# Graph layers and attention: z split between GpSimd and VectorE, h in fp16 parts

## The chip, the cores and the metric

The kernel runs on one core of a Trainium2 chip. The metric is the time of one execution on the device in microseconds, as the median of several runs. The engines are named PE (TensorE), DVE (VectorE), ACT (ScalarE), POOL (GpSimd) and SP (SyncE, which here only issues DMAs).

## What is computed

Sixteen batches of 512 nodes with 128 features; `adj` holds small integers, and here only 0 and 1 occur. Both layers begin with a layer norm and a ReLU. The first is two graph convolutions, the second an attention over the neighbours.

```python
def conv(x, w_rel, w_root, b):
    out = jnp.einsum('bnd,de->bne', x, w_root) + b
    for r in range(R):
        agg = jnp.einsum('bij,bid->bjd', masks[r], x) / deg[r]
        out = out + jnp.einsum('bjd,de->bje', agg, w_rel[r])
    return out
h = jax.nn.elu(conv(encoded_spans, w_rel1, w_root1, b1))
h = jax.nn.elu(conv(h, w_rel2, w_root2, b2))
...
scores = jnp.where(adj == 1, e_0, NEG_INF)
...
alpha = jax.nn.softmax(scores, axis=-1)
return jnp.einsum('bij,bjd->bid', alpha, h)
...
h = jnp.maximum(_layernorm(x, axis=-1), 0.0)
x = x + _L0_gnn_ref(h, ...)
h = jnp.maximum(_layernorm(x, axis=-1), 0.0)
x = x + _L1_gnn_ref(h, adj, ...)
```

`e_0` is the leaky ReLU (slope 0.2) of (h · a_0) times h transposed. With adj of 0 and 1 only, one of the two relations (adj == 1) has edges and only e_0 is needed; the kernel has a second pass for other values, which doesn't run here.

## The kernel before

Each batch is four tiles (t = 0 to 3) of 128 nodes on the partitions. All five engines have an instruction stream of their own, written out by hand as a long list of calls such as `z1_of(5); prob_lo_of(4, 3)`. An engine works its list strictly in order, and semaphores between engines hold it where data is missing. Batches overlap: while batch b passes through the attention, b+1 and b+2 are in the convolutions.

A batch b goes like this. SP loads x and adj. DVE takes statistics (L586) and means and variances (L594, `mean_var1`), POOL makes rstd from them by a power (L292, L295) and z = (x − mean) · rstd in four 128x128 pieces (`z1_of`, L305). ACT takes the ReLU of z as `h_hi` (L404) and DVE the rest as `h_lo` (L602), so that two reduced-precision numbers stand for one of fp32. The mask `adj == 1` is written by DVE as fp32r ones and zeros (L578), 128x2048 in one instruction. PE transposes z (L907), sums the mask for the degrees (L917), aggregates (`agg1_of`, L898: four products with h_hi as weights, four with h_lo, the mask streamed through), multiplies by w_root1 (L937) and w_rel1 (L948), and later does the second convolution in the same way (L955, L898, L971 to L976). The result `x2_kept` gets its own statistics, rstd (L313, L316) and z2 (`z2_of`, L325, on POOL), of which ACT and DVE make `h3_hi` (L446) and `h3_lo` (L700). PE transposes both (L987) and multiplies them into scores in four products per tile (L997 to L1008). DVE combines and takes the row minimum (`min_of`, L731), `bias_of` (L741) prepares the shift. ACT takes the exponential twice (`exp_of`), in fp32 (`prob`, L476) and in fp16 (L482); the low part is their difference, `prob_lo_of` on POOL (L336). `prob_parts` has two buffers, so tile t+2 waits for the transpose of tile t. SP issues the transpose of both parts by DMA (L227), PE multiplies them with h3 (`value_of`, L1017 to L1022), DVE divides and adds (`out_of`, L749, L752), and SP stores. `z1` has two buffers and `z2` one. The profile joins names that differ in a digit: `z` is z1 or z2, `h_hi` and `h_lo` are those of both layers.

The weights come by DMAs that ACT issues first (L379 to L382), nine in all, and one semaphore counts them all.

Of the kernel before, what the change touches and what calls it, by code (L numbers as in the profile page):

```python
# [18 lines left out]
P_SHIFT = 15 * math.log(2.0)  # L19

# [9 lines left out]
def build(nc, x, adj, w_rel1, w_root1, b1, w_rel2, w_root2, b2, a_k, out):  # L30
# [16 lines left out]
    with ExitStack() as ctx:  # L47
# [35 lines left out]
        mean_var1 = ring("mean_var1", 2, [TILES, 2])  # L83
        var_eps1 = ring("var_eps1", 2, [TILES])
# [20 lines left out]
        mean_var2 = ring("mean_var2", 2, [TILES, 2])  # L105
        var_eps2 = ring("var_eps2", 2, [TILES])
# [37 lines left out]
        s_weights = sem("s_weights")  # L144
# [8 lines left out]
        s_rstd1, s_z1, s_hhi, s_hlo = sem("s_rstd1"), sem("s_z1"), sem("s_hhi"), sem("s_hlo")  # L153
        s_deg, s_degmax, s_invdeg = sem("s_deg"), sem("s_degmax"), sem("s_invdeg")
# [32 lines left out]

        def wait_alone(eng, s_held, *waits):
# [20 lines left out]
        def _(sp):  # L209
            def load_x(b):  # L210
                if b >= 4:
                    sp.wait_ge(s_q2, b - 3)
                    sp.wait_ge(s_z1, b - 3)
                sp.dma_start(x_in[b % 4][:], x_tiles[b]).then_inc(s_x[b % 4], 16)
# [28 lines left out]
            transpose_of(0, 0); transpose_of(0, 1); transpose_of(0, 2); load_adj(6, 0); load_adj(6, 1)  # L243
            load_x(6); load_adj(6, 2); load_adj(6, 3); transpose_of(0, 3); transpose_of(1, 0)
            transpose_of(1, 1); load_adj(7, 0); load_adj(7, 1); load_adj(7, 2); load_adj(7, 3); store(0)
            load_x(7); transpose_of(1, 2); transpose_of(1, 3); transpose_of(2, 0); transpose_of(2, 1)
            transpose_of(2, 2); transpose_of(2, 3); load_x(8); store(1); load_adj(8, 0); load_adj(8, 1)
            load_adj(8, 2); load_adj(8, 3); transpose_of(3, 0); transpose_of(3, 1); transpose_of(3, 2)
            load_x(9); load_adj(9, 0); load_adj(9, 1); load_adj(9, 2); load_adj(9, 3); transpose_of(3, 3)
            transpose_of(4, 0); transpose_of(4, 1); store(2); transpose_of(4, 2); transpose_of(4, 3); load_x(10)  # L250
            load_adj(10, 0); transpose_of(5, 0); load_adj(10, 1); load_adj(10, 2); load_adj(10, 3)
            transpose_of(5, 1); store(3); load_adj(11, 0); load_adj(11, 1); load_adj(11, 2); transpose_of(5, 2)
            load_adj(11, 3); store(4); load_x(11); transpose_of(5, 3); transpose_of(6, 0); transpose_of(6, 1)
            load_adj(12, 0); transpose_of(6, 2); load_x(12); load_adj(12, 1); load_adj(12, 2); load_adj(12, 3)
            transpose_of(6, 3); transpose_of(7, 0); transpose_of(7, 1); load_adj(13, 0); load_adj(13, 1)
            store(5); load_x(13); transpose_of(7, 2); transpose_of(7, 3); load_adj(13, 2); load_adj(13, 3)
# [26 lines left out]
        def _(pool):  # L283
# [14 lines left out]
            def z1_of(b):  # L298
# [5 lines left out]
                for t in range(TILES):  # L304
                    last = nc.gpsimd.tensor_scalar(z1[b % 2][:, t, :], x_in[b % 4][:, t, :],  # L305
                                                   mean_var1[b % 2][:, t, 0:1], rstd1[b % 2][:, t:t + 1],
                                                   ALU.subtract, ALU.mult)
                last.then_inc(s_z1, 1)

            def rstd2_of(b):  # L310

                pool.wait_ge(s_mv2, b + 1)
                nc.gpsimd.tensor_scalar(var_eps2[b % 2][:], mean_var2[b % 2][:, :, 1], LN_EPS,  # L313
# [5 lines left out]
            def z2_of(b):  # L319
# [4 lines left out]
                for t in range(TILES):  # L324
                    last = nc.gpsimd.tensor_scalar(z2[:, t, :], x2_kept[:, b, t, :],  # L325
                                                   mean_var2[b % 2][:, t, 0:1], rstd2[b % 2][:, t:t + 1],
                                                   ALU.subtract, ALU.mult)
# [11 lines left out]
            rstd1_of(0); z1_of(0); rstd1_of(1); z1_of(1); rstd1_of(2); rstd1_of(3); z1_of(2); z1_of(3)  # L339
            rstd2_of(0); z2_of(0); rstd1_of(4); z1_of(4); rstd2_of(1); prob_lo_of(0, 0); z2_of(1)  # L340
            prob_lo_of(0, 1); prob_lo_of(0, 2); rstd1_of(5); z1_of(5); prob_lo_of(0, 3); prob_lo_of(1, 0)
            rstd2_of(2); z2_of(2); prob_lo_of(1, 1); prob_lo_of(1, 2); rstd1_of(6); prob_lo_of(1, 3); z1_of(6)
            rstd2_of(3); z2_of(3); prob_lo_of(2, 0); prob_lo_of(2, 1); rstd1_of(7); prob_lo_of(2, 2)
            prob_lo_of(2, 3); z1_of(7); rstd2_of(4); z2_of(4); prob_lo_of(3, 0); prob_lo_of(3, 1); rstd1_of(8)
            prob_lo_of(3, 2); prob_lo_of(3, 3); z1_of(8); rstd2_of(5); prob_lo_of(4, 0); z2_of(5)
            prob_lo_of(4, 1); prob_lo_of(4, 2); rstd1_of(9); z1_of(9); prob_lo_of(4, 3); prob_lo_of(5, 0)
            rstd2_of(6); z2_of(6); prob_lo_of(5, 1); prob_lo_of(5, 2); rstd1_of(10); z1_of(10); prob_lo_of(5, 3)
            prob_lo_of(6, 0); rstd2_of(7); z2_of(7); rstd1_of(11); prob_lo_of(6, 1); prob_lo_of(6, 2)
# [812 lines left out]
```

## Time and profile before

| | us |
|---|---|
| median of 3 runs | 338.54 (337.28 to 340.24) |
| the profiled execution's own time | 334.0 |
| its span in the trace | 331.9 |

The profile is of one execution; the time of that execution is 2.1 us above its span. In a busy row the figures are the busy time, its share of the span and the number of instructions. The ends of matmuls are modelled and overlap, so their mean durations are longer than the distance between two of them. "idle before" is what the engine stood still just before these instructions, and the releaser is who ended it.

### The profile page before, as it was taken

What the parts mean: (1) busy time and instruction counts of PE and PEld (TensorE: products, weight loads), DVE (VectorE), ACT (ScalarE), POOL (GpSimd) and SP (SyncE); (2) the same over time, 40 slices, a digit from 0 to 9 for tenths busy, and PEclk for the clock granted to TensorE, in tenths of its full rate; (3) what the DMA queues carried; (4) which work ended last, traced back from release to release, by engine and by line L of the source; (5) the groups of instructions that cost most, each with busy time, mean ns of one, the idle gap of its engine ahead of it and who ended that gap; (6) DMA issues with size and microseconds to landing.
All of it is one profiled execution on the core that took longest, in us unless ns stands there. A gap on an engine that the chain in (4) does not pass through costs nothing.

```text
span 331.9 us, 7420 instructions
## 1 busy us (share of the span) xinstructions
PE 284.4 (86%) x2234; PEld 221.4 (67%) x2234; DVE 252.2 (76%) x836; ACT 230.5 (69%) x403; POOL 234.8 (71%) x263
## 2 busy tenths in 40 slices
PE   8578979799989896997999799899889898966852
PEld 7356656777858685784787678668668676844542
DVE  3675886688989895787879798689698887785452
ACT  2655266797779785776977795888677896676640
POOL 3798439786978687796877659599969556766250
PEclk9799999799999997999999999999999999989676
DMA  7947102475737657369619283685483364264445
GB/s 225 309 138 247 32 16 51 111 177 129 159 64 165 156 138 139 74 165 281 116 32 237 54 204 93 129 219 116 80 193 63 64 113 80 67 125 91 82 96 116
DMA packets 95036, 42.71 MB, mean 129 GB/s; under 512 B 69906, under 2 KB 86804, under 8 KB 94996
## 3 DMA queue, kind: packets, MB, share of 16 engines
q1 hardware_dynamic: 93696, 41.96, 53.5%
q10 hardware_dynamic: 1300, 0.27, 0.4%
q8 instruction: 19, 0.31, 0.4%
q14 instruction: 21, 0.17, 0.2%
HBM read 21.24 MB, written 4.19 MB: 77 GB/s over the span
## 4 chain that ended last, share of the span: by engine, by line
PE 24%; POOL 22%; DMA 13%; issue 12%; ACT 8%; SPq 4%; DVE 3%; POOLq 0%; DVEq 0%; ACTq 0%
DMA probT<-prob_parts 12%; POOL z L305 6%; POOL z L325 6%; POOL prob_parts L336 5%; PE gnn_b L898 3%; ACT prob_parts L482 3%; POOL rstd L316 2%; PE score_ps L1002 2%; PE gnn_b L974 2%; PE gnn_b L976 2%; PE score_ps L1004 2%; PE score_ps L1008 2%; PE value_ps L1017 2%; SPq L227 2%; ACT prob L476 2%
## 5 line engine op out<-in xcount | busy, mean ns | idle before, releaser
L336 POOL TENSOR_TENSOR prob_parts<-prob,prob_parts 128x512 f16<-128x512 f32 x64 | 77.4, 1214 | 54.9 <-ACT prob_parts L482 54.0
L305 POOL TENSOR_SCALAR z<-x_in,mean_var,rstd 128x128 f32<-128x128 f32 x64 | 62.1, 983 | 1.2 <-POOL rstd L295 1.2
L325 POOL TENSOR_SCALAR z<-x_kept,mean_var,rstd 128x128 f32<-128x128 f32 x64 | 51.5, 817 | 2.8 <-POOL rstd L316 2.8
L482 ACT ACTIVATE prob_parts<-score,exp_bias 128x512 f16<-128x512 f32 x64 | 45.8, 715 | 9.0 <-DMA probT<-prob_parts 8.7
L1017 PE MATMUL value_ps<-h_hi,probT 128*128 128x130 f16 x256 | 38.0, 228 | 14.5 <-DMA probT<-prob_parts 12.5
L731 DVE CUSTOM_DVE_ANT_0 score<-score_ps,t 128x512 f32<-128x512 f32 x64 | 42.9, 681 | 8.0 <-ACT t L468 7.9
L476 ACT ACTIVATE prob<-score,exp_bias 128x512 f32<-128x512 f32 x64 | 46.0, 718 | 1.2 <-DVE exp_bias L741 0.9
L468 ACT ACTIVATE t<-score_ps 128x512 f32<-128x512 f32 x64 | 36.6, 595 | 13.7 <-PE score_ps L1008 10.4
L1002 PE MATMUL score_ps<-h3T_hi,g3T_hi 128*128 128x512 f32 x64 | 38.7, 605 | 7.2 <-DVE h3T_lo L709 7.2
L1017 PEld LDWEIGHTS value_ps<-h_hi,probT 128*128 128x128 f16 x256 | 25.0, 100 | 23.1 <-DMA probT<-prob_parts 14.3
L1019 PE MATMUL value_ps<-h_lo,probT 128*128 128x130 f16 x256 | 37.7, 226 | 0.0
L412 ACT ACTIVATE unmask<-adj_in 128x1024 bf16<-128x1024 int32 x32 | 33.7, 1058 | 0.5 <-DMA adj_in<-in_adj 0.5
L1019 PEld LDWEIGHTS value_ps<-h_lo,probT 128*128 128x128 f16 x256 | 25.9, 101 | 1.1 <-issue 1.0
L1022 PE MATMUL value_ps<-h_hi,probT 128*128 128x130 f16 x256 | 26.6, 228 | 0.0
L1004 PE MATMUL score_ps<-h3T_lo,g3T_hi 128*128 128x512 f32 x64 | 26.5, 414 | 0.0
L446 ACT ACTIVATE h_hi<-z 128x512 f16<-128x512 f32 x16 | 10.1, 629 | 23.3 <-POOL z L325 22.5
L1008 PE MATMUL score_ps<-h3T_hi,g3T_lo 128*128 128x512 f32 x64 | 26.2, 409 | 0.0
L700 DVE SCALAR_TENSOR_TENSOR h_lo<-z,h_hi 128x512 f16<-128x512 f32 x16 | 14.1, 881 | 15.4 <-ACT h_hi L446 10.1
L997 PE MATMUL score_ps<-unmask,minus_away_ident 128*128 128x512 bf16 x64 | 25.5, 398 | 0.3 <-DVE row_min L731 0.3
L974 PE MATMUL gnn_b<-w_root_sb,y1T 128*128 128x128 f32 x128 | 25.2, 279 | 0.0
L976 PE MATMUL gnn_b<-w_rel_sb,agg2T 128*128 128x128 f32 x128 | 25.1, 278 | 0.0
L752 DVE SCALAR_TENSOR_TENSOR y_out<-value_ps,inv_sum,x_kept 128x128 f32<-128x128 f32 x64 | 22.5, 351 | 2.3
(99 smaller groups left out, 736.0 us busy)
## 6 DMA issues: line engine op xcount, KB each, us to landing
adj_in<-in_adj SPq DMA_DIRECT2D x64, 256.0 KB, 3.6
x_in<-in_x SPq DMA_DIRECT2D x16, 256.0 KB, 3.3
out<-y_out SPq DMA_DIRECT2D x16, 256.0 KB, 3.0
probT<-prob_parts SPq DMA_TRANSPOSE x64, 3.1
w_root_sb<-in_L_gnn_w_root ACTq DMA_DIRECT2D x2, 64.0 KB, 3.6
w_rel_sb<-in_L_gnn_w_rel ACTq DMA_DIRECT2D x2, 64.0 KB, 4.1
a_cols<-in_L_gnn_a ACTq DMA_DIRECT2D x4, 0.5 KB, 5.9
b_rows<-in_L_gnn_b ACTq DMA_DIRECT2D x2, 0.5 KB
```

The lines of the kernel that those rows point to most:

```text
L305: last = nc.gpsimd.tensor_scalar(z1[b % 2][:, t, :], x_in[b % 4][:, t, :], mean_var1[b % 2][:, t, 0:1], rstd1[b % 2][:, t:t + 1], ALU.subt ...
L325: last = nc.gpsimd.tensor_scalar(z2[:, t, :], x2_kept[:, b, t, :], mean_var2[b % 2][:, t, 0:1], rstd2[b % 2][:, t:t + 1], ALU.subtract, AL ...
L336: nc.gpsimd.tensor_tensor(prob_parts[t % 2][:, NODES:2 * NODES], prob[t % 2][:], prob_parts[t % 2][:, 0:NODES], ALU.subtract).then_inc(s_p ...
L412: nc.scalar.activation(unmask[b % 4][:, tiles, :], adj_in[b % 2][:, tiles, :], ACT.Exp, scale=-200.0, accum_out=zeros_ones[:, 2 * b + half ...
L468: nc.scalar.activation(t4[t % 2][:], score_ps[n % 3][:], ACT.Relu, scale=(1 - SLOPE) / SLOPE).then_inc(s_t4, 1)
L476: nc.scalar.activation(prob[t % 2][:], score[n % 3][:], ACT.Exp, scale=-1.0, bias=exp_bias[b % 2][:, t:t + 1]).then_inc(s_prob, 1)
L482: nc.scalar.activation(prob_parts[t % 2][:, 0:NODES], score[n % 3][:], ACT.Exp, scale=-1.0, bias=exp_bias[b % 2][:, t:t + 1]).then_inc(s_p ...
L731: nc.vector.tensor_tensor_reduce(out=score[n % 3][:], in0=score_ps[n % 3][:], in1=t4[t % 2][:], scale=-SLOPE, scalar=3e38, op0=ALU.add, op ...
L1002: nc.tensor.matmul(score_ps[n % 3][:], g3T_hi[b % 2][:, tiled(t)], h3T_hi[b % 2][:], start=False, stop=False)
L1004: nc.tensor.matmul(score_ps[n % 3][:], g3T_hi[b % 2][:, tiled(t)], h3T_lo[b % 2][:], start=False, stop=False)
L1017: nc.tensor.matmul(value_ps[t % 2][:, 0:VCOLS], probT[t][:, j, :], h3_hi[b % 2][:, j, :], start=(j == 0), stop=False)
L1019: nc.tensor.matmul(value_ps[t % 2][:, 0:VCOLS], probT[t][:, j, :], h3_lo[b % 2][:, j, :], start=False, stop=False)
```

## The change

- z1 and z2 are computed as (x + (−mean)) · rstd. POOL makes the negated mean in an instruction of its own ahead of each rstd (`neg_mean1`, `neg_mean2`).
- rstd1 is scaled by 4096, as rstd2 was, so z1 and h are 4096 times larger. `h_hi` and `h_lo` are fp16 instead of fp32r. The aggregate product reads the mask as fp16, every second number: the upper half of an fp32 one is 1.875 in fp16. w_root1 and w_rel1 are divided by 4096 and 1.875 · 4096 by DVE (`scale_w`), after all nine weight loads.
- z1 of batches 0 and 1, z2 of batches 0, 1, 14 and 15, and the low parts of tiles 56 to 63 (batches 14 and 15) are computed by DVE, with the same shapes.
- The lists of calls of all five engines stand in another order.

```diff
+Z1_ON_DVE = (0, 1,)
+Z2_ON_DVE = (0, 1, 14, 15,)
+LO_ON_DVE = (56, 57, 58, 59, 60, 61, 62, 63,)
...
-        h_hi = ring("h_hi", 2, [TILES, DIM], F32R)
-        h_lo = ring("h_lo", 2, [TILES, DIM], F32R)
+        h_hi = ring("h_hi", 2, [TILES, DIM], F16)
+        h_lo = ring("h_lo", 2, [TILES, DIM], F16)
...
             def rstd1_of(b):
                 pool.wait_ge(s_mv1, b + 1)
-                nc.gpsimd.tensor_scalar(var_eps1[b % 2][:], mean_var1[b % 2][:, :, 1], LN_EPS, None,
-                                        ALU.add).then_inc(s_vareps1, 1)
+                nc.gpsimd.tensor_scalar(neg_mean1[b % 2][:], mean_var1[b % 2][:, :, 0], -1.0, None, ALU.mult)
+                nc.gpsimd.tensor_scalar(var_eps1[b % 2][:], mean_var1[b % 2][:, :, 1], LN_EPS,
+                                        1.0 / (H_SCALE * H_SCALE), ALU.add, ALU.mult).then_inc(s_vareps1, 1)
...
                     last = nc.gpsimd.tensor_scalar(z1[b % 2][:, t, :], x_in[b % 4][:, t, :],
-                                                   mean_var1[b % 2][:, t, 0:1], rstd1[b % 2][:, t:t + 1],
-                                                   ALU.subtract, ALU.mult)
+                                                   neg_mean1[b % 2][:, t:t + 1], rstd1[b % 2][:, t:t + 1],
+                                                   ALU.add, ALU.mult)
...
+            def scale_w():
+                dve.wait_ge(s_weights, WEIGHTS * 16)
+                nc.vector.tensor_scalar(w_root1_sb[:], w_root1_sb[:], 1.0 / H_SCALE, None, ALU.mult)
+                nc.vector.tensor_scalar(w_rel1_sb[:], w_rel1_sb[:], 1.0 / (1.875 * H_SCALE), None,
+                                        ALU.mult).then_inc(s_wscaled, 1)
...
-                aggregate(gnn_a, (h_hi[b % 2], h_lo[b % 2]), mask[b % 4], s_agg1)
+                aggregate(gnn_a, (h_hi[b % 2], h_lo[b % 2]), mask[b % 4][:].bitcast(F16)[:, :, 1:2 * NODES:2], s_agg1)
```

On DVE, at the start of the program, these instructions of batch 0 stood between the first statistics and the first h_lo (`deg` and `inv_deg` are of batch 0 too):

```order
L586 BN_STATS stats<-x_in 128x6 x4
L594 BN_AGGR mean_var<-stats 128x2 x4
L578 TENSOR_SCALAR mask<-adj_in 128x2048
L586 BN_STATS stats<-x_in 128x6 x4
L611 TENSOR_SCALAR zeros_ones<-gnn_a 128x4
L613 TENSOR_SCALAR deg<-gnn_a 128x4
```

Now there are:

```order
L618 BN_STATS stats<-x_in 128x6 x4
L626 BN_AGGR mean_var<-stats 128x2 x4
L636 TENSOR_SCALAR z<-x_in,neg_mean,rstd 128x128 x4
L597 TENSOR_SCALAR w_root_sb<-w_root_sb 128x128
L598 TENSOR_SCALAR w_rel_sb<-w_rel_sb 128x128
L610 TENSOR_SCALAR mask<-adj_in 128x2048
L646 SCALAR_TENSOR_TENSOR h_lo<-z,h_hi 128x512
L618 BN_STATS stats<-x_in 128x6 x4
```

z and the two scalings of the weights have moved in ahead of the mask, and h_lo ahead of the statistics of batch 1.

On DVE near the end, h3_lo of batch 15 (`h_lo` here) followed a shift of the exponential and an output of batch 13, and the minimum over the scores of tile (14, 2) came next:

```order
L741 TENSOR_SCALAR exp_bias<-row_min 128x1
L749 RECIPROCAL inv_sum<-value_ps 128x1
L752 SCALAR_TENSOR_TENSOR y_out<-value_ps,inv_sum,x_kept 128x128
L700 SCALAR_TENSOR_TENSOR h_lo<-z,h_hi 128x4x128
L731 ISA score,row_min<-score_ps,t 128x512
```

Now, at the same place:

```order
L796 TENSOR_SCALAR exp_bias<-row_min 128x1
L745 TENSOR_SCALAR z<-x_kept,neg_mean,rstd 128x128 x4
L805 TENSOR_TENSOR prob_parts<-prob,prob_parts 128x512
L813 RECIPROCAL inv_sum<-value_ps 128x1
L816 SCALAR_TENSOR_TENSOR y_out<-value_ps,inv_sum,x_kept 128x128
L805 TENSOR_TENSOR prob_parts<-prob,prob_parts 128x512
L755 SCALAR_TENSOR_TENSOR h_lo<-z,h_hi 128x4x128
L786 ISA score,row_min<-score_ps,t 128x512
```

z2 of batch 15 and the low parts of tiles (14, 0) and (14, 1) have come in ahead of h3_lo and the minimum.

## Rows read from the trace of the kernel before

**Rows 1.** The page, part 1: busy us (share of span) x instructions.
```profile
PE 284.4 (86%) x2234; PEld 221.4 (67%) x2234; DVE 252.2 (76%) x836; ACT 230.5 (69%) x403; POOL 234.8 (71%) x263
```

**Rows 2.** Timeline of PE, bias product: start us, us taken, engine, line.
```profile
44.09 0.48 PE L971 MATMUL gnn_b<-b_parts,ones_r 128*128 128x512 f32 x1
...
260.95 0.47 PE L971 MATMUL gnn_b<-b_parts,ones_r 128*128 128x512 f32 x1
```

**Rows 3.** Stretches: length; busy PE, PEld, DVE, ACT, POOL; PEclk; DMA share; GB/s.
```profile
44.09:260.95 216.86, 198.48 (x1597) 155.38 (x1594) 177.29 (x593) 165.26 (x291) 170.66 (x190) 0.98 0.56 129
289.52:331.90 42.38, 25.98 (x212) 19.39 (x210) 21.86 (x76) 22.60 (x39) 18.49 (x18) 0.78 0.49 100
```

**Rows 4.** Waits of PE in the middle: us in total, times, longest.
```profile
PE value_ps L1017 <- DMA probT<-prob_parts: 7.4, 5, 2.9
PE gnn_a L987 <- issue: 7.4, 5, 2.6
```

**Rows 5.** The chain that ended last, middle stretch, shares by line.
```profile
by line: issue 13.6%; DMA probT<-prob_parts 13.3%; POOL z L305 9.9%; POOL z L325 8.5%; POOL prob_parts L336 5.1%; PE gnn_b L898 3.9%; ACT prob_parts L482 3.3%; POOL rstd L316 3.3%; DMA adj_in<-in_adj 2.3%; PE gnn_b L974 2.2%; PE gnn_b L976 
```

**Rows 6.** Waits, whole run, POOL and ACT.
```profile
POOL prob_parts L336 <- ACT prob_parts L482: 54.0, 31, 5.1
ACT h_hi L446 <- POOL z L325: 22.5, 13, 4.7
```

**Rows 7.** One line each: count, ns min/median/max, first and last start us.
```profile
L305 POOL TENSOR_SCALAR z<-x_in,mean_var,rstd x64: 788/801/2281, 7.2 to 252.0; 128x128 f32<-128x128 f32 x64
L325 POOL TENSOR_SCALAR z<-x_kept,mean_var,rstd x64: 790/799/1760, 39.0 to 301.3; 128x128 f32<-128x128 f32 x64
L292 POOL TENSOR_SCALAR var_eps<-mean_var x16: 229/274/1201, 5.7 to 243.4; 128x4 f32<-128x4 f32 x16
L313 POOL TENSOR_SCALAR var_eps<-mean_var x16: 195/196/198, 37.5 to 297.4; 128x4 f32<-128x4 f32 x16
```

**Rows 8.** The page, part 5: count | busy us, mean ns | idle before.
```profile
L305 POOL TENSOR_SCALAR z<-x_in,mean_var,rstd 128x128 f32<-128x128 f32 x64 | 62.1, 983 | 1.2 <-POOL rstd L295 1.2
L325 POOL TENSOR_SCALAR z<-x_kept,mean_var,rstd 128x128 f32<-128x128 f32 x64 | 51.5, 817 | 2.8 <-POOL rstd L316 2.8
```

**Rows 9.** Timeline of POOL at the start.
```profile
1.18 0.29 POOL L287 TENSOR_SCALAR_AFFINE_SELECT ident<-ident 128x128 f32<-128x128 f32 x1 [0.20 <-POOL ident L284]
...
7.24 4.18 POOL L305 TENSOR_SCALAR z<-x_in,mean_var,rstd 128x128 f32<-128x128 f32 x4 [0.18 <-POOL rstd L295]
...
22.02 9.70 POOL L305 TENSOR_SCALAR z<-x_in,mean_var,rstd 128x128 f32<-128x128 f32 x8
```

**Rows 10.** Pieces of the chain on PE: start us, us, what.
```profile
283.06 0.22 PE score_ps L997
283.27 0.23 PE score_ps L1002
```

**Rows 11.** Three lines of DVE, as in rows 7.
```profile
L563 DVE TENSOR_SCALAR b_parts<-b_rows x1: 219/219/219, 16.4 to 16.4; 128x128 fp32r<-128x128 f32 x1
L602 DVE SCALAR_TENSOR_TENSOR h_lo<-z,h_hi x16: 652/678/1066, 13.1 to 265.0; 128x512 fp32r<-128x512 f32 x16
L700 DVE SCALAR_TENSOR_TENSOR h_lo<-z,h_hi x16: 673/912/1497, 42.9 to 303.4; 128x512 f16<-128x512 f32 x16
```

**Rows 12.** Loads of a_cols, the last two of four.
```profile
L382 ACTq DMA_DIRECT2D a_cols<-in_L_gnn_a x2: 497/585/673, 4.1 to 4.8; - x2
...
DMA to landing us min/median/max: 6.1/6.6/7.2
```

**Rows 13.** Timeline of DVE, the first mask.
```profile
8.49 1.23 DVE L578 TENSOR_SCALAR mask<-adj_in 128x2048 fp32r<-128x2048 int32 x1 [2.90 <-DMA adj_in<-in_adj]
```

**Rows 14.** Timeline of POOL, z2 of batch 15.
```profile
298.94 3.14 POOL L325 TENSOR_SCALAR z<-x_kept,mean_var,rstd 128x128 f32<-128x128 f32 x4 [0.20 <-POOL rstd L316]
```

**Rows 15.** Pieces of the chain at the end, on POOL.
```profile
315.25 1.18 POOL prob_parts L336
...
320.62 1.17 POOL prob_parts L336
```

More of the change, by code:

```diff
@@ L83, in build @@
         mean_var1 = ring("mean_var1", 2, [TILES, 2])
+        neg_mean1 = ring("neg_mean1", 2, [TILES])
         var_eps1 = ring("var_eps1", 2, [TILES])
@@ L105, in build @@
         mean_var2 = ring("mean_var2", 2, [TILES, 2])
+        neg_mean2 = ring("neg_mean2", 2, [TILES])
         var_eps2 = ring("var_eps2", 2, [TILES])
@@ L186, in tile_no, with done, z1_done, z2_done @@
             return b * TILES + t
+        def done(i, s_pool, s_dve, on_dve):
+            before = sum(k <= i for k in on_dve)
+            return (s_dve, before) if i in on_dve else (s_pool, i + 1 - before)
+        def z1_done(b):
+            return done(b, s_z1, s_z1_dve, Z1_ON_DVE)
+        def z2_done(b):
+            return done(b, s_z2, s_z2_dve, Z2_ON_DVE)
+        def prob_lo_done(n):
+            return done(n, s_problo, s_problo_dve, LO_ON_DVE)
         def wait_alone(eng, s_held, *waits):
@@ L247, in _ @@
[L247 to L256, printed above, removed]
@@ L369, in batch @@
                 for t in range(TILES):
-                    last = nc.gpsimd.tensor_scalar(z2[:, t, :], x2_again[:, t, :], mean_var2[0][:, t, 0:1],
-                                                   rstd2[0][:, t:t + 1], ALU.subtract, ALU.mult)
+                    last = nc.gpsimd.tensor_scalar(z2[:, t, :], x2_again[:, t, :], neg_mean2[0][:, t:t + 1],
+                                                   rstd2[0][:, t:t + 1], ALU.add, ALU.mult)
                 last.then_inc(r_z, 1)
@@ L595, in mean_var1_of, with z1_of @@
                 last.then_inc(s_mv1, 1)
+            def z1_of(b):
+                if b >= 2:
+                    dve.wait_ge(s_hlo, b - 1)
+                    dve.wait_ge(s_zT, b - 1)
+                dve.wait_ge(s_x[b % 4], arrivals(b, 4))
+                dve.wait_ge(s_rstd1, b + 1)
+                for t in range(TILES):
+                    last = nc.vector.tensor_scalar(z1[b % 2][:, t, :], x_in[b % 4][:, t, :],
+                                                   neg_mean1[b % 2][:, t:t + 1], rstd1[b % 2][:, t:t + 1],
+                                                   ALU.add, ALU.mult)
+                last.then_inc(s_z1_dve, 1)
             def h_lo_of(b):
-                dve.wait_ge(s_z1, b + 1)
+                dve.wait_ge(*z1_done(b))
                 dve.wait_ge(s_hhi, b + 1)
@@ L602, in h_lo_of @@
                 nc.vector.scalar_tensor_tensor(out=h_lo[b % 2][:], in0=z1[b % 2][:], scalar=0.0,
-                                               in1=h_hi[b % 2][:].bitcast(F32), op0=ALU.max,
+                                               in1=h_hi[b % 2][:], op0=ALU.max,
                                                op1=ALU.subtract).then_inc(s_hlo, 1)
@@ L693, in mean_var2_of, with z2_of @@
                 last.then_inc(s_mv2, 1)
+            def z2_of(b):
+                if b >= 1:
+                    dve.wait_ge(s_h3lo, b)
+                dve.wait_ge(s_x2, b + 1)
+                dve.wait_ge(s_rstd2, b + 1)
+                for t in range(TILES):
+                    last = nc.vector.tensor_scalar(z2[:, t, :], x2_kept[:, b, t, :],
+                                                   neg_mean2[b % 2][:, t:t + 1], rstd2[b % 2][:, t:t + 1],
+                                                   ALU.add, ALU.mult)
+                last.then_inc(s_z2_dve, 1)
             def h3_lo_of(b):
-                dve.wait_ge(s_z2, b + 1)
+                dve.wait_ge(*z2_done(b))
                 dve.wait_ge(s_h3hi, b + 1)
@@ L825, in _ @@
-            out_of(14, 3); out_of(15, 0); out_of(15, 1); out_of(15, 2); out_of(15, 3)
+            stats1_of(0); mean_var1_of(0); z1_of(0); scale_w(); mask_of(0); h_lo_of(0); stats1_of(1); deg_of(0)
+            inv_deg_of(0); mean_var1_of(1); stats1_of(2); stats1_of(3); mean_var1_of(2); z1_of(1); mask_of(1)
+            split_b2(); scale_a(); agg1T_of(0); deg_of(1); inv_deg_of(1); h_lo_of(1); mask_of(2); a1T_of(0)
+            mean_var1_of(3); y1T_of(0); agg1T_of(1); y1_lo_of(0); deg_of(2); mask_of(3); inv_deg_of(2)
```

463 lines of the change are left out of this document (241 added, 222 removed).

## The prediction

> **What bounds the kernel now.** I read the busy times and the stretches first, then the chain that ended last, then the waits. GpSimd is busy for 234.8 us of the 331.9, VectorE 252.2 and ScalarE 230.5 [rows 1]. The second convolution's bias product is issued once per batch: at 44.09 us for batch 1 and 260.95 for batch 13 [rows 2]. So 12 batches take 216.86 us, or 18.07 us each. I call this stretch the middle, and what surrounds it the start and the end.
>
> In the middle TensorE is busy for 198.48 of 216.86 us, 16.5 us per batch. Its granted clock is 0.98 there, and 0.78 in the last 42.38 us [rows 3]. It is idle for 18.4 us, 1.5 us per batch, and that is nearly all that any change off TensorE can win in the middle. Two waits make up 14.8 us of it, 7.4 us each: value products wait for the transposed exponentials, and the h3T products for something that the profile doesn't name [rows 4]; by the code it is h3_hi and h3_lo, which are made of z2. Both lie behind GpSimd. The chain that ended last passes through the two z groups for 9.9% and 8.5% of the middle, together 40 us, and the low parts of the exponentials take 5.1% [rows 5]. ScalarE waits 22.5 us for z2. On the other side GpSimd itself waits 54.0 us for the high parts [rows 6]. GpSimd is thus no full engine but a slow step in a chain, and TensorE is the engine that would be full next.
>
> **z on GpSimd.** A z piece (128x128) takes 801 and 799 ns in the median [rows 7], so a batch's four take 3.1 us or more, twice; with what other engines put in the way, the 128 pieces take 62.1 + 51.5 us, 0.89 each [rows 8]. No row has add followed by multiply with tensor scalars at 128 columns. Two rows hint that GpSimd treats this pair differently: on the same 4 columns, one operation (add alone, L292) takes at least 229 ns, and two (add, multiply, L313) take 196 ns in the median [rows 7]. Two operations in less time than one is what a path made for this pair would show. From above the price is bounded by the old 800 ns; from below by the select over 128x128 at 0.29 us [rows 9], the quickest row there that reads a tile of this size. Taken between, but near the lower end because of those two small rows: 350 ns, 1.4 us per batch instead of 3.2, so 1.8 us sooner each time. I keep 800 for the range. The negation itself (128x4, one operation) costs as L292, 0.23 us, ahead of each rstd.
>
> GPSIMD Engine Reference, section Performance versus the Vector engine, in the Trainium skill, says a tight loop needs some 1.8 cycles an element, 769 ns for 512; by it an estimate for 128 elements is 0.2 us a piece. Today's row, 800 ns for 128, is far above that and stands against taking the rule for every form; by the rule a batch's z would take 0.8 us.
>
> GpSimd's load falls: 104 pieces stay there, so 128 x 0.89 us becomes 104 x 0.35, and 8 of 64 low parts leave. That is 235 − 114 + 36 − 10 + 7 = about 155 us.
>
> What does the middle get of it? The chain offers 1.8 us twice per batch, TensorE has only 1.5 us of idleness. Since the order of all engines is laid anew and about half the idle stems from DMA landings and their queue, which GpSimd's z does not carry, I give 60% of 18.4 us: **11 us**. A score product with 16-bit operands occupies 0.22 us of the chain, one with fp32r 0.23 [rows 10]. The eight aggregate products per batch turn from the second kind to the first: 0.01 to 0.02 us each, 12 batches, **1.5 us**, since TensorE is nearly full there. h_lo on VectorE keeps its kind, 678 ns in the median [rows 11]; h_hi on ScalarE too. Middle: **−12.5 us**.
>
> **The start.** z of batch 0 runs from 7.24 for 4.18 us on GpSimd [rows 9]. On VectorE the nearest row is a 128x128 tensor-scalar operation, 219 ns [rows 11], so four take at most 0.9 us. z is ready at about 8.3 instead of 11.4. That gain doesn't arrive: the new scale_w stands between z and the mask on VectorE and waits for all weights. The last column of a is issued at 4.8 us and lands 7.2 us later, at 12.0 [rows 12]. The first mask ran at 8.49 [rows 13]; now it can't start before 12.4. Behind it stand h_lo, the degrees and so inv_deg, which the first aggregate needs. That one I put 1.5 us later than before. It is won back further on. z of batches 2 and 3 took 22.02 to 31.72 on GpSimd [rows 9], and the exponential e1T of batch 1 stood behind h_hi(3) on ScalarE. Now h_hi(3) stands behind e1T(1) and the two z take 2.8 us. Then z2(0) needs 0.9 us instead of 3.1 [rows 7]. Two to three of the four microseconds remain after the 1.5: **−2.5 us**. A full wait of 3.9 us on the mask, with nothing won back, is the worse bound, +2.
>
> **The end.** z2 of batch 15 runs from 298.94 for 3.14 us [rows 14]; on VectorE 0.9, so −2.2. z2 of batch 14 likewise, but only partly on the chain: −1.5. Low parts are on the last chain twice, at 315.25 and 320.62, for 1.18 and 1.17 us [rows 15]. VectorE takes some 0.68 for two SBUF inputs of this size (the nearest is h_lo of the first layer, 678 ns) [rows 11]: −1.0. What queues behind them on VectorE: min(15,0) now stands behind the low parts of tiles (14,2) and (14,3), and h3_lo(15) behind those of (14,0) and (14,1). They wait for exponentials and these for transposes. The score tiles of batch 15 come that much later, bounded by a ring turn of 5.4 us (320.62 − 315.25). Against that, a VectorE h3_lo took up to 1497 ns where GpSimd read at the same time, and 673 alone [rows 11]. I let the two cancel. End: −4.7, rounded to **−5 us**; with one ring turn lost it is about zero.
>
> The Trainium skill, SBUF — State Buffer, section Who interferes with whom, speaks against the moves: VectorE in a two-port mode, or with two SBUF inputs, and GpSimd block each other. The trace agrees (673 to 1497 ns for one operation). But where z and low parts move, GpSimd has no other work; by this rule they cost nothing, and by the rows at worst 0.8 us (1497 less 673 ns) for each of the eight low parts.
>
> **Sum.** 334.0 us (the profiled execution's own time) − 2.5 − 12.5 − 5 = 314.0. The median of the runs, 338.5, is 4.5 above that execution. The same 20 us off the median give **318.5 us**, 6% faster. Over about 1% (3.4 us) can be told from no change here.
>
> **Rivals.**
> A: as above, 318.5, own range 311 to 326.
> B: add-multiply is no quicker on GpSimd (800 ns stay). For it: both small rows differ by only 33 ns and have immediate scalars. Then the middle gains the 1.5 us of TensorE and pays two negations per batch, 0.46 us, of which I take half as on the chain (12 batches, 2.8 us). Start and end gain 2 and 5: −1.5 + 2.8 − 7 = −6, 332.5.
> C: z is quick, but the middle stays bound by other waits. For it: GpSimd's own 54.0 us of waiting, and 7.4 us of TensorE's idleness at transposes [rows 4, 6]. The middle gives only 4 us: 338.5 − 2.5 − 4 − 5 = 327.
> D, on the slower side: the mask now streams into the aggregate product as every second 16-bit number. If the engine reads that at half its rate, a product takes 0.46 us instead of 0.23, eight per batch 1.9 us more. TensorE's 16.5 us become 18.4, and with its 1.5 of waits kept, a batch takes 1.8 more: +22 − 7.5 = +14.5, 353. Against it: the fp32r rows read 4 bytes per step at full rate, the same span. It decides from a product of 0.31 us on (7.5 us / 96 products = 0.08 more).
>
> **Chances.** A 0.60, B 0.14, C 0.15, D 0.07; 0.04 for no cause named. Faster by over 1%: A and C less 0.03 for their tails, and half of B, which lies only 1.8% below the median: 0.79. Within 1%: the other half of B, those 0.03 and half of the unnamed: 0.12. Slower: D and the other half of the unnamed, 0.09. The range from 309 (A, with all of the 18.4 us won) to 334 (B with its worse start) holds A, C and most of B.
>
> **What would show it.** z pieces on GpSimd near 350 ns (B: 800); GpSimd busy near 155 us; TensorE's busy share in the middle above 94% and a batch at about 17.0 us (C: 17.7; D: above 19); the first mask on VectorE starting at 12.4; z2(15) to the first score of batch 15 shorter by 2 us; low parts of 0.68 us on VectorE. Wrong would make it: z no faster, a stall of VectorE behind the moved low parts, or aggregate products beyond 0.31 us.

## The result, and the profile after

The changed kernel takes 317.41 us in the median (315.33 to 320.24, four runs), the kernel before beside it 337.91 us; the ratio is 0.937 (95% interval 0.928 to 0.946). In a second group of runs on another chip it was 320.44 us, ratio 0.958 (0.951 to 0.966). Single executions of one kernel differ by 1 to 2% here, so I read stages and ratios rather than single times; a ratio uses only the executions within 1.5% of their kernel's fastest, while the medians hold all (six of e1's ten and three of e12's six lie outside), and the profiled executions of e1, e2 and e5 lie outside too. The profiled execution has a span of 316.5 us against 331.9.

Part 1 of the page, to set beside [rows 1]:

```profile
PE 280.4 (89%) x2234; PEld 209.2 (66%) x2234; DVE 262.3 (83%) x870; ACT 230.5 (73%) x403; POOL 168.5 (53%) x263
```

GpSimd fell from 234.8 to 168.5 us, VectorE rose by 10. TensorE's busy time fell by 4 us and its weight loads (PEld) by 12.

Busy time by stretch, cut at the bias products of batches 0, 1, 13 and 15 (columns as in [rows 3]):

```profile
0.00:32.38 32.38, 23.46 (x140) 15.60 (x141) 20.52 (x78) 14.17 (x26) 11.87 (x27) 0.84 0.69 214
32.38:44.33 11.95, 10.59 (x78) 7.50 (x78) 11.10 (x31) 6.29 (x11) 1.47 (x3) 1.00 0.26 81
44.33:246.07 201.74, 194.42 (x1597) 146.47 (x1594) 177.83 (x598) 164.04 (x290) 137.25 (x210) 0.98 0.62 138
246.07:275.83 29.76, 26.92 (x218) 21.13 (x216) 25.57 (x75) 24.16 (x42) 14.12 (x19) 1.00 0.50 98
275.83:316.50 40.67, 24.96 (x211) 18.54 (x211) 27.31 (x92) 21.80 (x36) 3.80 (x5) 0.87 0.51 100
```

Batches 1 to 13 take 201.74 us where they took 216.86: −15.1, a batch 16.8 us, TensorE busy for 96%. That is nearly the whole gain of this profile. The start is 0.2 us longer (44.33 against 44.09). From batch 13 to the end it is 70.43 against 70.95 us: −0.5.

The z pieces that stayed on GpSimd, those on VectorE, and the moved low parts (count, ns min/median/max, first and last start):

```profile
L329 POOL TENSOR_SCALAR z<-x_in,neg_mean,rstd x56: 441/448/1991, 26.8 to 233.3; 128x128 f32<-128x128 f32 x56
...
L350 POOL TENSOR_SCALAR z<-x_kept,neg_mean,rstd x48: 447/448/452, 69.9 to 259.1; 128x128 f32<-128x128 f32 x48
...
L745 DVE TENSOR_SCALAR z<-x_kept,neg_mean,rstd x16: 335/341/1299, 40.5 to 287.3; 128x128 f32<-128x128 f32 x16
...
L805 DVE TENSOR_TENSOR prob_parts<-prob,prob_parts x8: 681/692/693, 287.6 to 306.3; 128x512 f16<-128x512 f32 x8
```

A piece costs 448 ns on GpSimd against 800 [rows 7]; on VectorE 341. The maximum on VectorE, 1299 ns, will matter.

TensorE's waits in the middle stretch:

```profile
PE value_ps L1083 <- DMA probT<-prob_parts: 5.9, 3, 3.9
PE gnn_b L964 <- DVE y_lo L696: 0.8, 1, 0.8
PE score_ps L1068 <- DVE h3T_lo L764: 0.3, 1, 0.3
```

Of the two waits in [rows 4] the h3T products' 7.4 us is gone from the list, the one on transposing DMAs is the bound that is left, and 3.9 us of it is a single wait.

The chain that ended last, at the start (start us, us, what):

```profile
4.56 6.83 DMA a_cols<-in_L_gnn_a
11.41 0.04 DVE w_root_sb L597
11.45 0.10 issue
11.55 0.22 DVE w_rel_sb L598
11.77 1.13 DVE mask L610
12.91 0.60 DVE h_lo L646
...
16.58 3.57 PE gnn_a L964 x8
```

The load of a's small columns holds up scale_w and behind it the first mask, as the prediction had it. What it had not: TensorE stands idle 3.7 us for that mask, and its clock is then granted at 0.50, the 1.2 GHz level. The first aggregate's eight products (four with h_hi, four with h_lo) take 3.57 us at it; those of the second, at full clock, 1.97. The kernel before had such a stretch too, but a shorter one: behind 3.3 us of idleness its clock was 0.64 and 0.51 in the two steps from 12 to 16 us and 1.00 after, where the changed kernel's stays at 0.50 from 14 to 22 us.

### The profile page after: what moved, and what is told of

It reads as the page before. It is cut to its first block, busy times and chain, and to the rows that moved or that the text cites. A ratio compares the mean times of both kernels' runs of the same rounds, so it can differ in the third digit from the quotient of the medians.

```text
span 316.5 us, 7454 instructions
## 1 busy us (share of the span) xinstructions
PE 280.4 (89%) x2234; PEld 209.2 (66%) x2234; DVE 262.3 (83%) x870; ACT 230.5 (73%) x403; POOL 168.5 (53%) x263
## 4 chain that ended last, share of the span: by engine, by line
PE 51%; DMA 13%; DVE 10%; issue 8%; ACT 6%; POOL 6%; SPq 4%; ACTq 1%; DVEq 0%; POOLq 0%
DMA probT<-prob_parts 10%; PE gnn_b L964 8%; PE gnn_a L964 6%; PE gnn_c L1003 3%; PE value_ps L1083 3%; PE value_ps L1088 3%; PE value_ps L1085 3%; PE gnn_c L1014 3%; PE score_ps L1068 3%; POOL prob_parts L361 3%; PE gnn_b L1042 3%; PE gnn_b L1040 3%; PE score_ps L1074 2%; PE score_ps L1070 2%; PE score_ps L1063 2%
## 5 line engine op out<-in xcount | busy, mean ns | idle before, releaser
L361 POOL TENSOR_TENSOR prob_parts<-prob,prob_parts 128x512 f16<-128x512 f32 x56 | 65.3, 1167 | 63.4 <-ACT prob_parts L505 62.9
L1083 PE MATMUL value_ps<-h_hi,probT 128*128 128x130 f16 x256 | 37.1, 224 | 14.4 <-DMA probT<-prob_parts 11.8
L1085 PE MATMUL value_ps<-h_lo,probT 128*128 128x130 f16 x256 | 37.0, 223 | 0.0
L329 POOL TENSOR_SCALAR z<-x_in,neg_mean,rstd 128x128 f32<-128x128 f32 x56 | 29.2, 535 | 1.0 <-POOL rstd L319 0.8
L1088 PE MATMUL value_ps<-h_hi,probT 128*128 128x130 f16 x256 | 26.1, 225 | 0.0
L964 PE MATMUL gnn_b<-mask,y_hi 128*128 128x512 f32 x64 | 21.5, 460 | 1.2 <-DVE y_lo L696 1.2
L350 POOL TENSOR_SCALAR z<-x_kept,neg_mean,rstd 128x128 f32<-128x128 f32 x48 | 20.9, 448 | 2.1 <-POOL rstd L341 2.1
L315 POOL TENSOR_SCALAR neg_mean<-mean_var 128x4 f32<-128x4 f32 x16 | 4.6, 289 | 32.4 <-DVE mean_var L626 31.8
```

Of the source, the lines that this page charges most:

```text
L361: nc.gpsimd.tensor_tensor(prob_parts[t % 2][:, NODES:2 * NODES], prob[t % 2][:], prob_parts[t % 2][:, 0:NODES], ALU.subtract).then_inc(s_p ...
L964: last = nc.tensor.matmul(ps[:], part[:, t, :], masks[:, t, :], start=(n == 0), stop=(n == len(steps_left) - 1))
L1083: nc.tensor.matmul(value_ps[t % 2][:, 0:VCOLS], probT[t][:, j, :], h3_hi[b % 2][:, j, :], start=(j == 0), stop=False)
L1085: nc.tensor.matmul(value_ps[t % 2][:, 0:VCOLS], probT[t][:, j, :], h3_lo[b % 2][:, j, :], start=False, stop=False)
L1088: last = nc.tensor.matmul(value_ps[t % 2][:, 0:VCOLS], probT[t][:, TILES + j, :], h3_hi[b % 2][:, j, :], start=False, stop=(j == TILES - 1))
```

## The experiments

Three groups of four kernels. In each group they share a chip and the runs of the kernel before. The changed kernel itself ran in the second group only (e5); in the first, e4 is the nearest to it. The table collects the lengths of the stages from one profile of each (us; cuts at the bias products of batches 1, 13 and 15).

```
kernel                      median  ratio    to b1   b1-b13  b13-b15  b15-end
before                      -       1        44.09   216.86  28.57    42.38
changed                     317.41  0.937    44.33   201.74  29.76    40.67
e1 subtract                 334.02  0.987    43.69   217.96  30.09    42.5
e2 negate only              318.61  0.946    40.84   206.90  27.53    42.5
e3 fp32 parts               320.94  0.953    44.89   203.88  29.69    40.6
e4 scale later              317.28  0.943    42.03   203.99  29.34    41.6
e5 changed again            320.44  0.958    43.00   205.37  29.60    42.3
e6 transpose first          318.72  0.955    43.91   203.52  29.34    42.2
e7 transpose and scale      315.22  0.942    42.55   200.53  29.34    40.7
e8 end on GpSimd            316.82  0.949    44.25   202.15  27.29    40.7
e9 combined                 310.89  0.925    42.29   196.04  27.31    40.6
e10 order of before         318.70  0.946    43.25   203.90  27.41    42.5
e11 e9, start on GpSimd     311.19  0.927    41.11   198.34  27.31    42.0
e12 e9, end on VectorE      317.83  0.936    44.81   196.45  29.62    43.3
```

### Is it the cheaper z or the new order? (e1, e2, e10)

e1 takes the changed kernel and gives GpSimd's z its old form (z2 shown, z1 likewise):

```
-  neg_mean2[b % 2][:, t:t + 1], rstd2[b % 2][:, t:t + 1], ALU.add, ALU.mult
+  mean_var2[b % 2][:, t, 0:1], rstd2[b % 2][:, t:t + 1], ALU.subtract, ALU.mult
```

> The changed kernel, but GpSimd's z takes the mean with subtract, multiply as before; the negation stays and VectorE's z too. Theory 1 (the gain is the cheaper z on GpSimd): a piece costs 800 ns again in place of 448, GpSimd is busy some 36 us more (168 to 205), high parts wait for z again, and the time rises by 8 to 13 us, to 325 to 331. Theory 2 (the gain is the new order of the instructions, which keeps TensorE fed): GpSimd has slack in the new order, and the time rises by less than 3 us, to at most 320.

Measured: ratio 0.987 (0.981 to 0.992), where e4 beside it has 0.943. Nearly all of the gain is gone, as theory 1 had it. From its trace, one line and the middle stretch:

```profile
L350 POOL TENSOR_SCALAR z<-x_kept,mean_var,rstd x48: 792/797/1690, 73.0 to 275.8; 128x128 f32<-128x128 f32 x48
```
```profile
43.69:261.65 217.96, 200.36 (x1582) 147.45 (x1594) 180.68 (x597) 164.78 (x291) 173.51 (x210) 0.98 0.59 127
```

The piece is back at 797 ns and the middle at 217.96 us, as long as before the change, with fp16, the new order and all moves in place.

e2 is the other half: the kernel before with the reverse of that diff and the two negations, nothing else.

> The kernel before with the negated mean and add, multiply in GpSimd's z alone: no fp16 parts, nothing moved to VectorE, every order as before. Theory 1 (cheaper z): the larger part of the gain comes without any new order, 8 to 15 us, to 323 to 330. Theory 2 (new order): the stalls of TensorE are set by the order and stay, less than 4 us come, to at least 334.

Measured: 0.946 (0.936 to 0.956), 15.5 us less than the kernel before beside it and even somewhat more than theory 1 gave. The middle:

```profile
40.84:247.74 206.90, 198.39 (x1584) 155.94 (x1594) 176.98 (x594) 165.17 (x290) 141.50 (x214) 0.98 0.61 135
```

The middle loses 10.0 us with TensorE's busy time unchanged (198.4): only idle time went, 18.4 to 8.5 us. The start gains 3.2 us, with no z on VectorE at all.

e10 adds the rest of the arithmetic (fp16 parts, scaled weights) to e2's order:

```
-Z1_ON_DVE = (0, 1,)
-Z2_ON_DVE = (0, 1, 14, 15,)
-LO_ON_DVE = (56, 57, 58, 59, 60, 61, 62, 63,)
+Z1_ON_DVE = ()
+Z2_ON_DVE = ()
+LO_ON_DVE = ()
```

The lists of all five engines are those of the kernel before, with scale_w ahead of deg_of(0) on VectorE.

> All the arithmetic of the change (negated mean, fp16 parts, scaled weights) in the order of the kernel before, with z and all low parts on GpSimd. Theory 1 (the arithmetic is the gain; the new order and the moves are worth nothing or cost a little): 0.935 to 0.95 of the kernel before, at or under the changed kernel's ratio. Rival (the new order is needed for fp16's part of the gain): over 0.955.

Measured: 0.946 (0.941 to 0.950), between the changed kernel's two ratios, as theory 1 had it. So the new order as it stands in the changed kernel and the moves to VectorE bring nothing that these runs can show.

### The fp16 parts (e3)

```
-  h_hi = ring("h_hi", 2, [TILES, DIM], F16)
+  h_hi = ring("h_hi", 2, [TILES, DIM], F32R)
-  mask[b % 4][:].bitcast(F16)[:, :, 1:2 * NODES:2]
+  mask[b % 4]
```

The two edits are shown in part: h_lo changes like h_hi, and `scale_w` divides w_rel1 by 4096 without the 1.875.

> The changed kernel with the parts of h in fp32r and the plain mask as the moving operand of the first aggregate; the scaling stays. Theory 1 (the prediction's 1.5 us for the middle): the 32 products of an aggregate cost 7 to 10 ns more each, 0.1 us for each of 16 aggregates, and the time rises by 1 to 3 us, to 318.5 to 320.5. Rival (the weight loads are the bound of that stage, or fp32r parts also slow the writes of ScalarE and VectorE): over 4 us. Rival (hidden): within 0.7 us.

Measured: 0.953 (0.943 to 0.964); against e4 beside it, which differs otherwise only at the start, 3.7 us more in the median, intervals overlapping; that lies between theory 1 (up to 3 us) and its rival (over 4) and shows neither. Its middle is 203.88 us, 2.1 over the changed kernel's first profile, but 1.5 under that of e5, which is the same kernel. So the length of the middle does not settle it either. The busy weight loads (the first number behind PE's) tell what fp16 does:

```profile
44.89:248.77 203.88, 195.49 (x1582) 154.38 (x1594) 178.16 (x598) 164.12 (x290) 137.32 (x210) 0.98 0.62 136
```

PEld is 154.38 us with fp32r and 146.47 with fp16: each of the 96 loads of h (8 for each of 12 aggregates) takes 96 ns instead of 188. What that is worth shows from the first product of an aggregate to what follows its last, in batch 3, both at full clock; first fp16 in the changed kernel, then fp32r in e3:

```profile
50.67 1.07 PE L964 MATMUL gnn_a<-mask,h_hi 128*128 128x512 f16 x4
51.58 1.07 PE L964 MATMUL gnn_a<-mask,h_lo 128*128 128x512 f16 x4
52.48 1.02 PE L1003 MATMUL gnn_c<-hT,w_root_sb 128*128 128x512 f32 x2
```
```profile
51.15 1.18 PE L964 MATMUL gnn_a<-mask,h_hi 128*128 128x512 f32 x4
52.17 1.08 PE L964 MATMUL gnn_a<-mask,h_lo 128*128 128x512 f32 x4
53.09 1.02 PE L1003 MATMUL gnn_c<-hT,w_root_sb 128*128 128x512 f32 x2
```

That is 1.81 against 1.94 us, and 1.81 against 1.93 in the median over the aggregates of both profiles: 0.12 us for each, 1.4 us for 12 batches. An aggregate has eight such products; the 32 of the expectation are wrong. e10 against e2 gives 3.0 us for the middle, in the old order, but no difference in the ratio. More than 1.4 us is not shown.

### The start (e4)

```
-  z1_of(0); scale_w(); mask_of(0); h_lo_of(0); stats1_of(1); deg_of(0)
+  z1_of(0); mask_of(0); h_lo_of(0); stats1_of(1); scale_w(); deg_of(0)
```

> The changed kernel, but VectorE scales the two weights after the first mask, the first low part and the statistics of batch 1, and no longer ahead of the first mask. Theory 1 (the wait for the loads of the small columns at 11.4 us holds up the whole start): the first mask starts at 8.5 in place of 11.7, and the bias product of batch 1 comes 1.5 to 3 us sooner than 44.3; the time falls to 314.5 to 316. Rival (the start is bound by the loads of the adjacency or by ScalarE behind it): the bias product of batch 1 stays within 0.7 us of 44.3 and the time stays within 1 us.

Measured: 0.943 (0.934 to 0.952). The bias product of batch 1 comes at 42.03 us, 2.3 sooner; those of batches 8 and 9 at 164.48 and 180.04, to a hundredth where the changed kernel has them. The mask starts at 8.52 us, as theory 1 had it, but the time did not follow. The start was won and wholly lost again before batch 8: 1.3 of the 2.3 us were gone at batch 3 (74.69 against 75.71), and 0.7 were left at batch 7 (141.39 against 142.09). These last went at the long wait of the changed kernel. Its chain there:

```profile
149.24 0.03 issue
149.27 7.85 DMA probT<-prob_parts
157.12 0.05 issue
157.17 0.29 PE value_ps L1083
```

and SyncE's queue ahead of it:

```profile
146.27 0.38 SPq L236 DMA_DIRECT2D x_in<-in_x  x1
146.74 1.40 SPq L242 DMA_DIRECT2D adj_in<-in_adj  x3
148.19 0.42 SPq L253 DMA_DIRECT2D out<-y_out  x1
148.71 0.45 SPq L242 DMA_DIRECT2D adj_in<-in_adj  x1
149.27 11.20 SPq L249 DMA_TRANSPOSE probT<-prob_parts  x3
```

The transpose of batch 5, tile 3 stands behind six transfers of 256 KB issued in the 3 us before, and lands after 7.85 us; in the last batch, with the queue clear, one takes 3.2. TensorE idles until 157.17 and then runs on at clock 0.50 until 162 us. From the bias product of batch 7 to that of batch 8 it is 22.4 us, where the middle's average is 16.8.

### That wait (e5, e6, e7, e9)

e5 is the changed kernel unchanged; e6 moves the one transpose; e7 is e6 with e4's edit.

```
-  load_x(11); load_adj(11, 0)
-  load_adj(11, 1); load_adj(11, 2); store(4); load_adj(11, 3); transpose_of(5, 3); transpose_of(6, 0)
+  transpose_of(5, 3); load_x(11); load_adj(11, 0)
+  load_adj(11, 1); load_adj(11, 2); store(4); load_adj(11, 3); transpose_of(6, 0)
```

> The changed kernel as it is, beside the others of this group. Both theories: 0.93 to 0.945 of the kernel before; a profile with the long wait of TensorE for a transposing DMA between the bias products of batches 7 and 8 (3.9 us in the first profile) again if it is a thing of the order and not of chance.

> The changed kernel with one step moved on the DMA queue of SyncE: the transpose of batch 5, tile 3 stands ahead of the five loads for batch 11. Theory 1 (that transpose lands after 7.85 us in place of 3.2 because it stands behind 1.25 MB of loads): it lands after 3 to 4 us, the wait of 3.9 us goes and with it the stretch at half clock behind it, and the time falls by 3 to 6 us against the changed kernel. Rival (the transposes are slow there for another reason, or the next wait takes its place): within 1.5 us.

> That and the later scaling of the weights together. Theory 1 (the 2.3 us that the later scaling won by batch 1 were lost again at the same wait for the transposing DMA before batch 8): now both show, 5 to 8 us less than the changed kernel. Rival (the start's gain is taken up anywhere by waits for loads): no more than the transpose moved alone, within 1 us of it.

e5: the ratio, 0.958, lies above the 0.93 to 0.945 expected, but the wait is there again, 4.0 us, with batches 7 to 8 taking 22.6 us: it is the order's. e6: 0.955 (0.948 to 0.961) against e5's 0.958, no difference. Theory 1 was right on the transpose, which lands after 3.2 us in place of 7.85, and wrong on the time: the wait changed its name. TensorE's in that place, then VectorE's:

```profile
PE gnn_a L983 <- DVE agg1T L671: 4.0, 1, 4.0
```
```profile
DVE stats L618 <- DMA x_in<-in_x: 4.3, 1, 4.3
```

The low part of that tile is only ready at 150.1 us here; SyncE takes its queue in order, so load_x(11), issued at 146.27 in the changed kernel, now went out at 151.50, VectorE's statistics of batch 11 waited for x, and agg1T stands behind them. e7: 0.942 (0.933 to 0.951), 5 us under e5 in the median, as theory 1 had it, though e6 alone gained nothing; there the same two waits are 2.8 and 3.2 us.

e9 puts the transpose between x and the adjacency, keeps e4's edit, and takes the end back to GpSimd:

```
-  load_x(11); load_adj(11, 0)
-  load_adj(11, 1); load_adj(11, 2); store(4); load_adj(11, 3); transpose_of(5, 3); transpose_of(6, 0)
+  load_x(11); transpose_of(5, 3); load_adj(11, 0)
+  load_adj(11, 1); load_adj(11, 2); store(4); load_adj(11, 3); transpose_of(6, 0)
```

> The changed kernel with three edits: the weights scaled later, the end (z of batches 14 and 15, the last eight low parts) on GpSimd, and on SyncE's queue the transpose of batch 5, tile 3 behind the load of x for batch 11 but ahead of its four adjacency loads. Theory 1 (moving that transpose ahead of the load of x only made the statistics of batch 11 wait for x, 4.3 us, so with x first neither is late): no wait over 2 us between the bias products of batches 7 and 8, their distance under 19 us in place of 22.5, and the time 0.93 of the kernel before or less, 6 to 9 us under the changed kernel. Rival (a further wait on the same queue takes its place): the distance stays over 21 us and the time at 0.94 or more.

Measured: 310.89 us, ratio 0.925 (0.920 to 0.929). Its six runs (308.03 to 312.97) lie below all ten of the changed kernel, though these ran on other chips. From its trace, the waits of TensorE between 120 and 180 us, and the middle:

```profile
PE value_ps L1085 <- DMA probT<-prob_parts: 0.4, 1, 0.4
```
```profile
42.29:238.33 196.04, 192.27 (x1582) 144.86 (x1594) 177.90 (x598) 163.91 (x290) 136.85 (x210) 1.00 0.63 142
```

The transpose lands after 3.3 us, and batches 7 to 8 take 15.9 us. The middle is 5.7 us shorter than the changed kernel's first profile; 2.2 of them are TensorE's busy time, which a wait lengthens by the half-clock stretch behind it. The three edits ran together here, so their shares are read from stages only.

### The end and the start on GpSimd (e8, e12, e11)

e8: `Z2_ON_DVE = (0, 1,)`, `LO_ON_DVE = ()`, the calls moved to the places in GpSimd's list that they had before.

> The changed kernel with z of batches 14 and 15 and the last eight low parts back on GpSimd, all other orders kept. Theory 1 (the prediction: these moves are worth 5 us at the end): the stretch from the bias product of batch 15 to the end grows from 40.7 to 45 us and the time by 3 to 5 us. Theory 2 (the moves are worth little, since what stood behind GpSimd now stands behind the transposing DMAs and ScalarE's queue): under 2 us.

Measured: 0.949 (0.942 to 0.956), 3.6 us less in the median than e5 beside it, with intervals that overlap. Theory 1 misses: undoing the move costs nothing, and the stages show a gain. From the bias product of batch 13 to the end it is 68.0 us against 70.0 to 72.6 in all seven profiles with the end on VectorE up to here. It lies mostly between the bias products of batches 13 and 15, 27.3 us against 29.3 to 30.1. The changed kernel's VectorE and GpSimd there, and TensorE's wait:

```profile
272.11 2.97 DVE L745 TENSOR_SCALAR z<-x_kept,neg_mean,rstd 128x128 f32<-128x128 f32 x4
275.01 0.68 DVE L704 TENSOR_TENSOR agg2T<-gnn_b,inv_deg_bc 128x512 f32<-128x512 f32 x1
```
```profile
272.36 2.38 POOL L361 TENSOR_TENSOR prob_parts<-prob,prob_parts 128x512 f16<-128x512 f32 x2 [1.89 <-ACT prob_parts L505]
```
```profile
PE gnn_b L1037 <- DVE agg2T L704: 1.9, 1, 1.9
```

z of batch 14 stands ahead of agg2T of batch 15, so that its 1.1 us alone would delay agg2T. Four pieces take 1.1 us elsewhere; here 2.97, while GpSimd makes two low parts, the longest piece 1299 ns. At this place it is 2.97 or 2.98 us in all eight profiles with the end on VectorE (e12 among them). In e8 agg2T starts at 272.29. The Trainium skill, SBUF — State Buffer, section Who interferes with whom, says that VectorE in a two-port mode, or with two SBUF inputs, and GpSimd lock each other out of a shared port pair; the trace agrees with its 2.97 us in place of 1.1. No run here tells the lock from another cause of that delay.

e12 is e9 with the end on VectorE but its queues mended:

```
-  stats2_of(15); out_of(13, 0); out_of(13, 1); min_of(14, 0); mean_var2_of(15)
+  stats2_of(15); mean_var2_of(15); out_of(13, 0); out_of(13, 1); min_of(14, 0)
-  exp_of(14, 0); exp_of(14, 1); h3_hi_of(15)
+  h3_hi_of(15); exp_of(14, 0); exp_of(14, 1)
```

> As the combined kernel with the end on VectorE as in the change, but with the queues mended: the variance of batch 15 ahead of two outputs of batch 13 on VectorE, z of batch 15 ahead of a minimum, and its high part ahead of two exponentials on ScalarE. Theory 1 (the move gained nothing because z of batch 15 stood behind outputs that wait for transposing DMAs, and its high part behind exponentials that wait for them too): from the bias product of batch 15 to the end 38 to 39.5 us in place of 40.7, and at or under the combined kernel's time. Rival (the low parts on VectorE's queue are the cost): 1 to 4 us over the combined kernel, as the changed kernel was over the one with its end on GpSimd.

Measured: 0.936 (0.929 to 0.942), above e9's interval: the rival. In the profiles 2.3 us are batches 13 to 15 again and 2.7 the last stretch; the start, whose edits are e9's, also came 2.5 later in this profile. The high part of batch 15 is ready at 283.7; its low part:

```profile
286.22 0.69 DVE L805 TENSOR_TENSOR prob_parts<-prob,prob_parts 128x512 f16<-128x512 f32 x1
286.83 0.69 DVE L755 SCALAR_TENSOR_TENSOR h_lo<-z,h_hi 128x512 f16<-128x512 f32 x1
```

It stands behind low parts of the exponentials on VectorE, which wait for ScalarE. TensorE waits 4.7 us ahead of the products that take these parts in that profile, in e9 1.8; the profile names no releaser for this wait.

e11 is e9 with z of batches 0 and 1 on GpSimd (`Z1_ON_DVE = ()`, `Z2_ON_DVE = ()`, and the calls in GpSimd's list).

> As the combined kernel, but z of batches 0 and 1 back on GpSimd too, so nothing is left of the moves. Theory 1 (VectorE's z is ready at 8.5 and GpSimd's at some 10, and VectorE has a hole there): the bias product of batch 1 comes 0.5 to 2.5 us later than in the combined kernel and the time rises by as much. Rival (the start is set by the loads and by VectorE's own queue, which the four pieces lengthen): within 0.5 us, or sooner.

Measured: 0.927 (0.922 to 0.931) against e9's 0.925: the same. Batch 1's bias product came 1.2 us sooner in its profile, but e4, e7, e9 and e12, which share their start, spread from 42.03 to 44.81, so terms of a microsecond or two at the start are not resolved by one profile each. e12's is the late one, with the clock at 0.50 from 22 to 26 us where the others have 1.00.

e11 also tells what a new order can bring. It has nothing on VectorE that e10 has not, and the same arithmetic; it differs from e10 only in the order of the lists, which is the changed kernel's with e9's edits. Both ran in one group: 0.927 against 0.946, intervals apart, 7.5 us in the medians. So the new order is worth something once those edits are in.

## Why the prediction came out as it did

**The forecast.** 318.5 us was said, 317.41 measured; 20 us less was said, 20.5 measured in medians, 15.4 in the profiled pair of spans, 14.8 in the second group's medians. Case A happened, but its three terms are not those of the sum: the middle brought all of it, 15.1 us in the first profile and 11.5 in e5's, and start and end together nothing. That the median came within 1.1 us is luck in part: the kernel before had its profiled execution 3.9 us under its median and the changed kernel 0.9 over, and the other two measures give about 15.

**z on GpSimd.** The direction from the two small rows was right, and e1 and e2 show that this piece is the cause of nearly the whole gain. Its size was off: 448 ns where 350 was said, from an end (0.29 us) that was too low. So GpSimd is at 168.5 us, not 155 (the pieces take 50.1 us where 36 were said). Rival B needed 800 ns and fell. It is not told apart here whether the operation (add for subtract) or where the per-partition mean is read from makes the piece quick; both changed at once.

**The middle, −12.5.** Measured −15.1 in one profile and −11.5 in the other (e5). The 11 us for z were well sized: e2 gives 10.0. So were the 1.5 us for fp16: the rows give 1.4. The reason given for them, the product's 0.22 against 0.23, leaves out that the weight loads fell from 188 to 96 ns; which of the two makes the 0.12 us of an aggregate is not separated here. "60% of 18.4, since about half the idle is DMA" was a fair reading: what is left are transposing DMAs, and e9's middle, with no wait of TensorE over 0.4 us from 120 to 180 us, is 5.7 us shorter. Rival C (4 us) fell. Rival D fell with the row of the aggregate's product, whose mask is read as every second 16-bit number: 387 ns for 512 columns, against 393 before.

```profile
L964 PE MATMUL gnn_a<-mask,h_hi x64: 385/387/628, 16.6 to 254.5; 128*128 128x512 f16 x64
```

**The start, −2.5.** The delay was right: mask 11.69 (12.4 said), first aggregate 1.45 later (1.5 said). The step that failed is the winning back: at batch 1 it is 0.2 us later than before, and 1.1 sooner in e5. z of batches 2 and 3 took 4.4 us, not 2.8; z on VectorE 1.1 per batch, not 0.9; and the longer half-clock stretch behind the 3.7 us of idleness was in no term. e2, with no move to VectorE, has the better start; and a gain there (e4) was gone by batch 8.

**The end, −5.** Measured −0.5, and +1.0 in e5; the moves cost some 3.6 us by the medians of e8 (intervals overlapping) and 3.8 by the ratios of e12 against e9 (intervals apart). Two steps failed. "Where z and low parts move, GpSimd has no other work; by this rule they cost nothing": at z of batch 14 GpSimd was making the low parts of batch 13, and four pieces took 2.97 us; and even undisturbed they stand ahead of agg2T of batch 15, which no term had. And the queueing behind the moved parts, let cancel, is not zero once the rest is mended (e12). z of batch 15 itself did get quicker, and from its start to the first score it is 6.5 us where it was 9.4; part of that gain was spent before it, on the late bias product of batch 15, and the last stretch itself, 40.67 us in the first profile, was 42.3 in e5, no shorter than the 42.38 before.

## What to carry to other kernels

When an engine has slack but stands in every chain, price its instructions in all the forms that compute the same: going from 800 to 448 ns a piece was worth more here (15.5 us, e2) than a new order for five engines, which brought nothing that shows as it stood, and 7.5 us once a few of its entries were moved (e11 against e10). Move work to a second engine only after reading what the first does in those same microseconds, and what stands behind the work in the second's queue. Where two kernels differ at the start and meet again at the same microsecond, look there for an entry of a queue that stands in the wrong place; an entry moved ahead delays whatever it passes if its data is not ready (e6), so move it only past transfers that nobody waits for yet (e9).

## What the hardware showed that I had not expected

A wait costs TensorE twice: behind 3.7 to 4 us of idleness the granted clock was 0.50 for some microseconds (14 to 22 us, 156 to 162 us), and eight products took 3.57 us in place of 1.97. A transposing DMA took 7.85 us behind six 256 KB transfers and 3.2 without (3.2 and 3.3 for the same one where it was moved ahead, e6 and e9). GpSimd's two-operation form on 128x4 is quicker than its one-operation form beside it, and the same tensor-scalar on 128x128 takes 448 or 797 ns by its pair of operations or the place of its mean (the two were not separated). The small ones, in the changed kernel (one operation, then add and multiply):

```profile
L315 POOL TENSOR_SCALAR neg_mean<-mean_var x16: 229/233/1081, 5.6 to 230.2; 128x4 f32<-128x4 f32 x16
...
L316 POOL TENSOR_SCALAR var_eps<-mean_var x16: 194/199/658, 5.9 to 230.5; 128x4 f32<-128x4 f32 x16
```
